# Selective-scan layer: scans and output products of two groups at a time, drives kept in a buffer on chip

**Profiler page.** The page is one execution under the profiler, slowest core; times in us unless marked ns, Lnnn a source line. Parts: engine busy times, 40 slices in busy tenths (PEclk is TensorE's granted clock), DMA queues, the critical chain, the costliest instruction groups (busy, mean ns, idle before and its releaser), DMA issues. The chain is left out here.

```text
span 2211.9 us, 37708 instructions
## 1 busy us (share of the span) xinstructions
PE 1847.0 (84%) x12570; PEld 954.9 (43%) x12597; DVE 1705.2 (77%) x3548; ACT 1478.2 (67%) x2916; POOL 1163.3 (53%) x717
## 2 busy tenths in 40 slices
PE   2799999999998639982988888888888888757996
PEld 0366666666666339981322222222222222213553
DVE  4768778778765336770599999999999999966876
ACT  0688888888887327772566666666666666436776
POOL 0212222222221115872688999999999999850001
PEclk7899999999999759996899999999999999788998
DMA  4000110110110112211010111111111101014432
GB/s 156 25 20 26 36 40 26 32 43 25 31 35 21 35 33 67 88 62 54 25 30 25 35 35 35 34 35 35 35 35 35 35 30 30 20 33 106 108 84 76
DMA packets 104014, 97.73 MB, mean 44 GB/s; under 512 B 9184, under 2 KB 86160, under 8 KB 103456
## 3 DMA queue, kind: packets, MB, share of 16 engines
q1 hardware_dynamic: 96480, 77.15, 12.4%
q0 software_dynamic: 6784, 18.10, 2.4%
q10 hardware_dynamic: 576, 0.28, 0.0%
HBM read 46.39 MB, written 28.13 MB: 34 GB/s over the span
## 5 line engine op out<-in xcount | busy, mean ns | idle before, releaser
L1838 POOL TENSOR_TENSOR hc<-h,c_rep 128x1024 f32<-128x1024 f32 x256 | 629.9, 2474 | 90.3 <-DVE h L1820 88.5
L1820 DVE TENSOR_TENSOR_SCAN h<-decay,bank 128x1024 f32<-128x1024 f32 x240 | 548.6, 2286 | 22.4 <-issue 0.9
L1710 ACT ACTIVATE decay<-bank,neg_a_r 128x510 f32<-128x510 f32 x512 | 323.0, 683 | 260.0 <-PE bank L1596 259.7
L1582 PE MATMUL bank<-u_in,sel_rows 32*128 32x512 f32 x960 | 292.7, 685 | 100.6 <-DVE h L1820 100.5
L1596 PE MATMUL bank<-delta,sel_rows 32*128 32x512 f32 x1024 | 344.5, 687 | 0.2 <-ACT decay L1710 0.2
L1808 DVE TENSOR_TENSOR bank<-bank,b_rep 128x1024 f32<-128x1024 f32 x240 | 289.9, 1208 | 21.1 <-PE bank L1582 21.1
L1045 POOL DMA_INDIRECT rows_in_dram<-row,idx x64 | 63.0, 985 | 310.7 <-DVE row L1018 296.1
L642 ACT ACTIVATE es<-bank 128x384 f32<-128x384 f32 x512 | 209.0, 499 | 21.9 <-PE bank L466 21.8
L1582 PEld LDWEIGHTS bank<-u_in,sel_rows 32*128 32x128 f32 x960 | 77.0, 192 | 282.0 <-DVE h L1820 207.5
L1611 PE MATMUL bank<-hc,y_sel 128*32 128x512 f32 x1024 | 146.9, 649 | 0.8 <-POOL hc L1838 0.8
L1618 PE MATMUL bank<-xpad,w_conv 128*128 128x512 f32 x256 | 132.2, 632 | 2.9 <-ACT xc L1758 1.4
(11 more groups left out here) (338 smaller groups left out, 4162.9 us busy)
## 6 DMA issues: line engine op xcount, KB each, us to landing
r_tw<-r_o_t SPq DMA_DIRECT2D x96, 128.0 KB, 2.3
xvs<-xv SPq DMA_DIRECT2D x16, 512.0 KB, 2.9
u_wide<-u_rep_dram SPq DMA_DIRECT2D x32, 256.0 KB, 3.6
xs<-rows_in_dram SPq DMA_DIRECT2D x72, 68.0 KB
w<-in_w_dram SPq DMA_DIRECT2D x2, 2048.0 KB
front<-in_x_dram SPq DMA_DIRECT2D x16, 256.0 KB
xlb_dram<-front SPq DMA_DIRECT2D x16, 256.0 KB
xlb_m<-xlb_dram SPq DMA_DIRECT2D x16, 256.0 KB
```

The source lines that it names most:

```text
L1582: last = pe.matmul(BD[n % 2][:, i * STEP:(i + 1) * STEP], sel[at:at + 32, r, :], u_in[p if n < NS else q][at:at + 32, hf, :], start=True, ...
L1710: act.activation(decay[n % 4][:, i, :, 1:], seq(DL[i])[:, :, 1:], ACT.Exp, scale=c["neg_a_r"][:, hf, g:g + 1]).then_inc(s["n_da"], 1)
L1820: dve.tensor_tensor_scan(flat(h[n % RING]), decay[n % 4].rearrange("p i b t -> p (i b t)"), BD[n % 2] if n else flat(drive_0), 0.0, ALU.mu ...
L1838: pool.tensor_tensor(hc[n % RING][:, :, :], h[n % RING][:, :, :], c_rep[p][:, :].unsqueeze(1).to_broadcast([P, 2, STEP]), ALU.mult).then_i ...
```

**Timings so far.**

- median of three runs: 2206.85 us (2206.17 to 2207.72)
- the profiled execution, own time: 2213.61 us
- its span: 2211.9 us
- busy over the span: PE 84%, DVE 77%, ACT 67%, POOL 53%
- 1300 to 1400 us (in the layer's steady state): PE 91.02, DVE 94.51, ACT 69.39, POOL 93.63 us busy, granted clock 0.98
- 1500 to 1600 us: PE 88.04, DVE 94.72, ACT 68.52, POOL 91.47 us busy, granted clock 0.95

**Reference program.**

```python
xv  = silu(conv(x @ W_in) + conv_b)                 # 256 channels
ssm = xv @ W_x                                      # dt_raw (8), Bp (16), Cp (16)
delta = softplus(dt_raw @ W_dt + b_dt)
dA  = exp(delta[..., None] * A)                     # 256 channels x 16 states
dBx = delta[..., None] * Bp[:, :, None, :] * xv[..., None]
h   = associative_scan(h[t] = dA[t] * h[t-1] + dBx[t])   # along the 256 tokens
y   = einsum('bldn,bln->bld', h, Cp) + xv * D
out = y @ W_out
```

**Change tried.** Scans and products go by two groups (128 x 2048 elements), so there are 8 of each in a step where there were 16. The drives, still one operation for each group, are no longer written back to the bank but to one half of one of two new buffers `driven_by` on chip, and every scan reads decay and drive from there. h, hc and decay become rings of three buffers of double size. The order of GpSimd's other operations between the products stays about the same; TensorE may refill a bank once its drive is made, where it waited for the scan.

```diff
-        RING = 8
+        RING, TWOS = 3, NS // 2
-        decay = [sb(f"decay{n}", [P, 2, 2, T]) for n in range(4)]
-        h = [sb(f"h{n}", [P, 2, STEP]) for n in range(RING)]
-        hc = [sb(f"hc{n}", [P, 2, STEP]) for n in range(RING)]
+        decay = [sb(f"decay{n}", [P, 4, 2, T]) for n in range(RING)]
+        h = [sb(f"h{n}", [P, 4, STEP]) for n in range(RING)]
+        hc = [sb(f"hc{n}", [P, 4, STEP]) for n in range(RING)]
+        driven_by = [sb(f"drive{n}", [P, 4, STEP]) for n in range(2)]
...
             # TensorE, u_row(n)
-                since(pe, s["n_h"], first + n - 1)
+                since(pe, s["n_dbx"], driven(u, n - 4 if n % NS == 2 else n - 2))
...
             # VectorE, drive(n)
-                dve.tensor_tensor(pair_of(BD[n % 2]), pair_of(BD[n % 2]),
+                to = driven_by[(first + n) // 2 % 2]
+                dve.tensor_tensor(to[:, 2 * (n % 2):2 * (n % 2) + 2, :], pair_of(BD[n % 2]),
                                   b_rep[...]..., ALU.mult).then_inc(s["n_dbx"], 1)
...
-                since(dve, s["n_hc"], first + n - (RING - 1))
-                dve.tensor_tensor_scan(flat(h[n % RING]), decay[n % 4].rearrange("p i b t -> p (i b t)"),
-                                       BD[n % 2] if n else flat(drive_0), 0.0, ALU.mult, ALU.add).then_inc(s["n_h"], 1)
-            for n in range(NS):
-                scan(n)
-                drive(n + 1)
+                since(dve, s["n_hc"], 2 * (at - RING + 1))
+                dve.tensor_tensor_scan(flat(h[at % RING]), decay[at % RING].rearrange("p i b t -> p (i b t)"),
+                                       flat(driven_by[at % 2]), 0.0, ALU.mult, ALU.add).then_inc(s["n_h"], 2)
+            for m in range(TWOS):
+                scan(m)
+                drive(2 * m + 2)
+                drive(2 * m + 3)
...
             # GpSimd, product(m)
-                pool.tensor_tensor(hc[n % RING][:, :, :], h[n % RING][:, :, :], c_rep[p][:, :].unsqueeze(1).to_broadcast([P, 2, STEP]),
-                                   ALU.mult).then_inc(s["n_hc"], 1)
+                pool.tensor_tensor(hc[at % RING][:, :, :], h[at % RING][:, :, :], c_rep[p][:, :].unsqueeze(1).to_broadcast([P, 4, STEP]),
+                                   ALU.mult).then_inc(s["n_hc"], 2)
...
             # GpSimd, the drive of group 0, after product 6 of 8 (before: after 13 of 16)
+                    pool.tensor_tensor(driven_by[0][:, 0:2, :], u_wide[:, :, :], b_rep[q][:, :].unsqueeze(1).to_broadcast([P, 2, STEP]),
+                                       ALU.mult).then_inc(s["n_first"], 1)
```

More of the change, by code:

```diff
@@ L1494, in scan_layer @@
         c_rep = two("c_rep", [P, STEP])
-        decay = [sb(f"decay{n}", [P, 2, 2, T]) for n in range(4)]
-        h = [sb(f"h{n}", [P, 2, STEP]) for n in range(RING)]
-        hc = [sb(f"hc{n}", [P, 2, STEP]) for n in range(RING)]
+        decay = [sb(f"decay{n}", [P, 4, 2, T]) for n in range(RING)]
+        h = [sb(f"h{n}", [P, 4, STEP]) for n in range(RING)]
+        hc = [sb(f"hc{n}", [P, 4, STEP]) for n in range(RING)]
+        driven_by = [sb(f"drive{n}", [P, 4, STEP]) for n in range(2)]
         yt = two("yt", [P, DHV, STEP])
         u_wide = sb("u_wide", [P, 2, STEP])
-        drive_0 = sb("drive_0", [P, 2, STEP])
         y2r = sb("w_y2", [P, TS, D])
@@ L1610, in y_quad @@
                 for st in range(4):
-                    last = pe.matmul(Y[32 * st:32 * st + 32, :], c["y_sel"][:, r, :], hc[(2 * i + st // 2) % RING][:, st % 2, :],
+                    last = pe.matmul(Y[32 * st:32 * st + 32, :], c["y_sel"][:, r, :], hc[(TWOS * u + i) % RING][:, st, :],
                                      start=False, stop=r == 3, tile_position=(0, 32 * st), skip_group_check=True)
@@ L1704, in decays @@
                     return
-                since(act, s["n_h"], first + n - 3)
+                since(act, s["n_h"], first + n - 2 * RING + 1)
                 hf, r, st = group(n)
@@ L1709, in decays @@
                     act.wait_ge(s["n_d"], 2 * first + (2 * n + i + 1))
-                    act.activation(decay[n % 4][:, i, :, 1:], seq(DL[i])[:, :, 1:], ACT.Exp,
+                    act.activation(decay[(first + n) // 2 % RING][:, 2 * (n % 2) + i, :, 1:], seq(DL[i])[:, :, 1:], ACT.Exp,
                                    scale=c["neg_a_r"][:, hf, g:g + 1]).then_inc(s["n_da"], 1)
@@ L1807, in drive, with scan @@
                 dve.wait_ge(s["n_u"], driven(u, n))
-                dve.tensor_tensor(pair_of(BD[n % 2]), pair_of(BD[n % 2]),
+                to = driven_by[(first + n) // 2 % 2]
+                dve.tensor_tensor(to[:, 2 * (n % 2):2 * (n % 2) + 2, :], pair_of(BD[n % 2]),
                                   b_rep[p if n < NS else q][:, :].unsqueeze(1).to_broadcast([P, 2, STEP]), ALU.mult).then_inc(s["n_dbx"], 1)
-            def scan(n):
+            def scan(m):
                 if not states:
@@ L1813, in scan @@
                     return
-                dve.wait_ge(s["n_da"], 2 * first + (2 * n + 2))
-                if n == 0:
+                at = TWOS * u + m
+                dve.wait_ge(s["n_da"], 2 * first + (4 * m + 4))
+                if m == 0:
                     dve.wait_ge(s["n_first"], k - 1)
-                else:
-                    dve.wait_ge(s["n_dbx"], driven(u, n))
-                since(dve, s["n_hc"], first + n - (RING - 1))
-                dve.tensor_tensor_scan(flat(h[n % RING]), decay[n % 4].rearrange("p i b t -> p (i b t)"),
-                                       BD[n % 2] if n else flat(drive_0), 0.0, ALU.mult, ALU.add).then_inc(s["n_h"], 1)
@@ L1823, in dve_step @@
-            for n in range(NS):
-                scan(n)
-                drive(n + 1)
+                dve.wait_ge(s["n_dbx"], driven(u, 2 * m + 1))
+                since(dve, s["n_hc"], 2 * (at - RING + 1))
[5 more added lines that the diff above has]
+                drive(2 * m + 3)
@@ L1828, in pool_step, with product @@
         def pool_step(pool, k, half, p, a, b, states, o, fin):
             q, u = 1 - p, k - 2
-            def product(n):
+            def product(m):
                 if not states:
                     return
-                if n == 0:
+                at = TWOS * u + m
+                if m == 0:
                     pool.wait_ge(s["b_c"], k - 1)
-                pool.wait_ge(s["n_h"], u * NS + n + 1)
-                since(pool, s["n_y"], 8 * u + ((n - RING) // 2 + 1))
-                pool.tensor_tensor(hc[n % RING][:, :, :], h[n % RING][:, :, :], c_rep[p][:, :].unsqueeze(1).to_broadcast([P, 2, STEP]),
-                                   ALU.mult).then_inc(s["n_hc"], 1)
@@ L1841, in pool_step @@
-            for n in range(NS):
-                product(n)
-                if n == 2 and b:
+                pool.wait_ge(s["n_h"], 2 * at + 2)
+                since(pool, s["n_y"], at - RING + 1)
+                pool.tensor_tensor(hc[at % RING][:, :, :], h[at % RING][:, :, :], c_rep[p][:, :].unsqueeze(1).to_broadcast([P, 4, STEP]),
+                                   ALU.mult).then_inc(s["n_hc"], 2)
+            for m in range(TWOS):
+                product(m)
+                if m == 1 and b:
@@ L1844, in pool_step @@
                     pool.wait_ge(s["a_back"], k)
                     pool.tensor_tensor(mag[:, :, :], mag[:, :, :], one_up[:, :, :], ALU.subtract).then_inc(s["a_lost"], 1)
-                elif n == 3 and b:
+                elif m == 2 and b:
                     pool.wait_ge(s["a_lost"], k)
                     pool.tensor_tensor(log[:, :, :], log[:, :, :], mag[:, :, :], ALU.add).then_inc(s["a_soft"], 1)
-                elif n == 5 and b:
+                elif m == 3 and b:
                     pool.wait_ge(s["a_soft"], k)
@@ L1853, in pool_step @@
                     pool.tensor_tensor(delta[q][:, :, :], pre[:, :, :], log[:, :, :], ALU.add).then_inc(s["b_delta"], 1)
-                elif n == 7 and b:
+                elif m == 4 and b:
                     pool.wait_ge(s["b_delta"], k)
@@ L1858, in pool_step @@
                     pool.tensor_tensor(u_in[q][:, :, :], delta[q][:, :, :], xv[q][:, :, :], ALU.mult).then_inc(s["b_u"], 1)
-                elif n == 9 and fin:
+                elif m == 6 and b:
+                    pool.wait_ge(s["d_in"], 32 * k)
+                    pool.wait_ge(s["b_b"], k)
+                    since(pool, s["n_h"], NS * (k - 2) + NS - 2)
+                    pool.tensor_tensor(driven_by[0][:, 0:2, :], u_wide[:, :, :], b_rep[q][:, :].unsqueeze(1).to_broadcast([P, 2, STEP]),
+                                       ALU.mult).then_inc(s["n_first"], 1)
+                if m == 5 and fin:
                     pool.wait_ge(s["w_on"], k - 3)
@@ L1863, in pool_step @@
                     pool.tensor_tensor(y3[:, :, :], on[:, :, :], y2r[:, :, :], ALU.add).then_inc(s["w_y3"], 1)
[L1864 to L1869, removed]
         def steps(eng, step):
@@ L1901, in _ @@
             dve.memset(xpad[:, :, 0:TAPS - 1], 0.0)
-            for n in range(4):
```

(1 more changed line is left out.)

**Predicted.** GpSimd was to bound the kernel at 83.4 us a step: 27.5 us more in each of 15 steps, 412 us, plus about 16 us in the last, makes 428 us more, so 2635 us (range 2565 to 2695 us).

**Outcome.** New time over old: 1.1898, so slower.

The kernel after takes 2636.29 us (median of 10 runs, 2627.59 to 2638.57) against 2208.54 us in the same series: a ratio of 1.1898, with a 95% interval from 1.1862 to 1.1935. The profiled execution took 2634.07 us, its span is 2632.3 us.

What follows compares the result with a forecast made beforehand.

Steps and rivals of the forecast that it cites:

- That one scan in 16 already had the new form, and that GpSimd nearly stopped beside it: Kernel before: one scan in 16 reads both operands on chip; GpSimd's products lose 1.96 us during its 2.28 us.
- The sum: Per step, GpSimd needs 37.5 us for products, 11.9 and 1.2 for other operations, 32.8 lost to scans: 83.4 us.
- That GpSimd would bound and VectorE have room, at 54.7 us at most in a step, and wait for the ring: Steady state: GpSimd needs 83.4 us a step; VectorE, with double scans of at most 4.57 us, waits for the ring.
- That products would be drawn out: GpSimd's products nearly stop beside on-chip scans; each double scan should take about 4.1 us from GpSimd.
- That fewer starts and earlier refills of the banks would be hidden: VectorE: eight fewer scan starts a step and slightly earlier bank refills save time there, but hidden behind GpSimd.

**Why the size of the prediction was right and its picture of the two engines was not.**

The change made the kernel slower by 19% because every scan now reads both its operands from buffers on chip, and such a scan and one of GpSimd's operations on these buffers cannot run together: one waits until the other is done. With the place of the drives changed alone, scans and products still single, the kernel took 2614.6 us against 2215.78 in its series, 18% more, where the whole change costs 19%. With only every second drive in a buffer it took 2393.31 us (8% more). A step, which brings one pair of sequences through the states, takes 82.5 us after the change against 56.1 before (means of twelve in the steady state).

- *That one scan in 16 already had the new form, and that GpSimd nearly stopped beside it.* Right, and it carried the forecast. Three products beside that one scan, 8.99 instead of 7.03 us, were the whole evidence; with the drives of alternate groups moved, the two forms of scan stood side by side at 3923 and 2286 ns.
- *The sum: GpSimd's 50.6 us of work in a step plus 32.8 us for eight double scans, 83.4 us; 2635 us in all.* Measured were 82.5 us from one step to the next (GpSimd's 128 x 512 addition starts at 1301.34 us and, twelve steps later, at 2291.63) and 2636.29 us. The sum of a step holds whichever engine does the waiting, as exclusion puts the scans and GpSimd's work one after the other: in those 990 us there are only 6.0 in which neither a scan nor a GpSimd operation runs. That the total came within 2 us is partly luck. All 428 us were forecast for the steps with states, whose stretch grew by 404.4; 16.0 us came ahead of it and behind it, which the sum had at nothing, and the last 7 are the difference between the growth of the medians (427.8 us) and that of the profiled executions.
- *That GpSimd would bound and VectorE have room, at 54.7 us at most in a step, and wait for the ring.* This step failed. A double scan took 7.74 us, not at most 4.57, and VectorE was busy for 96.06 of 100 us in the steady state, GpSimd for 82.49. The forecast had read the collision as one that only GpSimd pays, since in the kernel before the scan happened to start first (at 1298.94 us, the product at 1299.10). The wait falls on whoever starts second. After the change the product starts just ahead of the scan (1347.03 and 1347.37 us), so the scan waits 4 us (8.45 us where it takes 4.42 alone); then GpSimd's addition comes while the scan runs, and takes 6.47 instead of 2.36 us. With the products taken out (the multiplication by C left out), the scans that met nothing took 4.42 us, and the time fell to 2298.46 us.
- *That products would be drawn out.* In the kernel after they were not: 4515 ns for a double one. GpSimd lost 33.7 us a step elsewhere: four 128 x 1024 operations of 6.47 instead of about 2.37 us and a small one of 5.39 instead of 1.29, 20.5 us together, and 13.2 us idle, for the states and for a transfer. With scans and products single the products were drawn out, to 3660 ns from 2482: which operation is hit depends on the order of the starts.
- *That fewer starts and earlier refills of the banks would be hidden.* A double scan by itself saves 0.15 us on two single ones (4.42 against 4.57), 1.2 us in a step, far below the 26.4 us that a step grew by. The products' doubling alone gained nothing either: with scans left single and on the bank the kernel took 2304.06 us, 4% more; by its rows this is the one scan of a step with both operands in buffers, which then took 6.55 instead of 2.28 us and also waited 2.8 us for its drive.

The kernel with the drives moved alone is 22 us below the whole change (in another series, where the kernel before took 7 us more). About 16 of the 22 lie in the stretch from the first scan to the last (1288.0 against 1303.6 us), as its steps are 0.9 us shorter (81.6 and 82.5 us). What makes them shorter was not tried. Nor was a double scan with its drive in the bank, which would show what the change is worth without the collision.

**What to carry to other kernels.**

Before an operand of a VectorE instruction is moved from a bank to a buffer on chip, see whether the other tensor operand is there too and what GpSimd does at that time: if both hold, add the two engines' times instead of taking the larger. One instruction that already had the new form was enough here to price it, but look at both engines' rows beside it, in both orders of starting. An engine that is 96% busy may be waiting; compare the length of its rows with that of the same work beside an idle partner.

**What the runs showed of the hardware.**

- Waiting for the other engine appears in the profile as busy time of the instruction, not as idle time: the double scan is shown as 4.42 us beside an idle GpSimd, 6.43 us behind an operation of 2.36 us and 8.45 us behind one of 4.51 us. So of the 62.7 us in a step that VectorE's scans seem to work in the steady state after the change (8 x 7.84), 35.4 (8 x 4.42) are work.
- There is almost no sharing: behind a product of 4.51 us that began 0.34 us earlier, the scan ended 4.3 us after the product did, against 4.42 us by itself, and the addition behind that scan ended 2.1 us after it, against 2.36 by itself. The Trainium skill ("Perfetto Trace Analysis", Identifying the Most-Contended Engine) takes the occupancy of VectorE and GpSimd as a fair measure of how close they are to their limit. Here the trace does not agree: VectorE at 96.06 us in 100 did 4.42 us of work in every 7.84 us of scan, and the measurement decides.
- TensorE, with the same instructions, was granted a mean clock of 0.845 over the span against 0.924 before (0.81 against 0.98 from 1300 to 1400 us), and the matmuls that copy the rows of u went from 685 to 841 ns. It did not set the step: in the steady state it was busy for 73.41 of 100 us.
